# A two-layer graph attention kernel: layer 1's mask turned by DMA instead of TensorE, with a new order of TensorE's work

### What does this kernel compute?

```python
h = relu(layernorm(x))                     # layer 0, mask adj == 1 (entries here are 0 or 1)
e0 = leaky_relu(einsum('bid,bjd->bij', h * a_0, h), 0.2)
x = x + softmax(where(adj == 1, e0, -9e15), axis=-1) @ h
h = relu(layernorm(x))                     # layer 1, softmax over axis 1: over the rows i
hw = h @ W; s1 = hw @ a[:128]; s2 = hw @ a[128:]
e = leaky_relu(s1[:, :, None] + s2[:, None, :], 0.2)
x = x + elu(softmax(where(adj > 0, e, -9e15), axis=1) @ hw)
```

### What does the change do?

The mask rows go into a ring of four bf16 tiles, and a DMA transpose on SyncE's queue writes each of them, turned, into an SBUF tile of its graph (`mask_t`, three graphs). `turn_mask` on TensorE is gone, and `low` reads `mask_t`. TensorE's order in a slot becomes scores, turn, aggregate of the tile before, the h1, s1 and h0 rounds, mix, hw; in the first slots two score tiles are in flight, in `ps_score` and `ps_agg`. The products with W and with the two vectors of a are one matmul of 130 columns, and s1 is made by eight transposes of a broadcast column. Masks are made three tiles ahead in place of two, and the other engines' order follows TensorE's.

```diff
+FILL = LAG - 1
+MASK_AHEAD = 3
+ADJ_RING, EDGE_RING, Z_RING, PT_RING, N1_RING = 4, 4, 3, 2, 4
+HW_COLS = D + 2
...
-        no_edge = [sb(f"no_edge{i}", [P, T, N], BF16) for i in range(3)]
+        no_edge = [sb(f"no_edge{i}", [P, N], BF16) for i in range(EDGE_RING)]
+        mask_t = [sb(f"mask_t{i}", [P, T, N], BF16) for i in range(3)]
...
+        def scores_bank(m):
+            return ps_agg if m % 2 == 1 and m <= FILL else ps_score
...
+            def turn_mask(m):          # SyncE
+                b, t = divmod(m, T)
+                sp.wait_ge(mask_ready, m + 1)
+                after(sp, w1_ready, T * (b - 2))
+                sp.dma_start_transpose(mask_t[b % 3][:, :, t * P:(t + 1) * P],
+                                       no_edge[m % EDGE_RING][:, :]).then_inc(mask_turned[m % EDGE_RING], 16)
...
                 if n + MASK_AHEAD + ADJ_RING < G:
                     load_adj(n + MASK_AHEAD + ADJ_RING)
+                if n + MASK_AHEAD < G:
+                    turn_mask(n + MASK_AHEAD)
...
             def mask(m):               # GpSimd
                 pool.wait_ge(adj_loaded[m % ADJ_RING], 16 * (m // ADJ_RING + 1))
-                after(pool, mask_done, T * (b - 2))
-                pool.tensor_scalar(no_edge[b % 3][:, t, :], adj_in[m % ADJ_RING][:, :], -1.0, FAR,
+                after(pool, scores_done, m - EDGE_RING + 1)
+                after(pool, mask_turned[m % EDGE_RING], 16 * (m // EDGE_RING))
+                pool.tensor_scalar(no_edge[m % EDGE_RING][:, :], adj_in[m % ADJ_RING][:, :], -1.0, FAR,
                                    ALU.add, ALU.mult).then_inc(mask_ready, 1)
...
             def low(v):                # VectorE
-                dve.wait_ge(mask_done, v + 1)
+                if u == 0:
+                    for turned_ in mask_turned:
+                        dve.wait_ge(turned_, 16 * (T // EDGE_RING) * (b + 1))
                 dve.wait_ge(leaky1_ready, v + 1)
                 gate(gate_low)
                 nc.vector.tensor_tensor_reduce(
-                    out=n1[v % N1_RING][:, :], in0=ps_mask[:, :], in1=n1[v % N1_RING][:, :], scale=-1.0,
+                    out=n1[v % N1_RING][:, :], in0=mask_t[b % 3][:, u, :], in1=n1[v % N1_RING][:, :], scale=-1.0,
...
+            def products_hw(b):        # TensorE
+                wait_taken(("hw", b))
+                for t in range(T):
+                    ...
+                    ins = nc.tensor.matmul(out_, h1_t[:, t * P:(t + 1) * P], w_wide[:, :], start=True, stop=True)
+
+            def turn_s1(b):
+                pe.wait_ge(hw_tail_taken, b + 1)
+                pe.wait_ge(turn_taken, TAKEN["hw", b])
+                turn(("s1", b), lambda c: hw[b % 2][:, c, D:D + 1].to_broadcast([P, P]))
...
             for n in range(SLOTS):
                 v = n - LAG
-                if 1 <= n <= G:
-                    pe.wait_ge(y0_ready, n)
-                    turn(("y", n - 1), lambda c: z[(n - 1) % Z_RING][:, c * P:(c + 1) * P])
-                if n < G:
-                    scores(n)
+                if n <= FILL:
+                    if n >= 1:
+                        turn_y(n - 1)
+                    for m in score_tiles(n):
+                        scores(m)
+                else:
+                    for m in score_tiles(n):
+                        scores(m)
+                    if n <= G:
+                        turn_y(n - 1)
...
+                if 0 <= v - 1 < G:
+                    aggregate(v - 1)
...
-                if 0 <= v + 1 < G:
-                    turn_mask(v + 1)
-                if 0 <= v < G:
-                    aggregate(v)
```

More of the change, by code:

```diff
@@ L43, in graph_at, with score_tiles, list_rounds @@
     return b if rest == 0 and 0 <= b < B else None
[L46 to L68, removed]
+def score_tiles(n):
+    if n == 0:
+        return [0, 1]
+    m = n + 1 if n < FILL else n
+    return [] if n == FILL or m >= G else [m]
+def list_rounds():
     order = [("h0", 0)]
     for n in range(SLOTS):
-        order += rounds_before_mix(n) + rounds_after_mix(n)
-    return {what: k for k, what in enumerate(order)}
-ROUND = count_rounds()
+        if 1 <= n <= G:
+            order.append(("y", n - 1))
+        for what, slot in (("h0", TURN0_SLOT), ("h1", HW_SLOT), ("s1", S_SLOT), ("hw", HW_SLOT)):
+            b = graph_at(n, slot)
+            if b is not None and (what, b) != ("h0", 0):
+                order.append((what, b))
+    return order
+ROUNDS = list_rounds()
+ROUND = {what: k for k, what in enumerate(ROUNDS)}
+TAKEN, taken = {}, 0
+for round_ in ROUNDS:
+    taken += 0 if round_[0] == "y" else 2
+    TAKEN[round_] = taken
 def after(engine, sem, value):
@@ L133, in gat_kernel @@
         s2_08 = sb("s2_08", [P, T])
-        hw = sb("hw", [P, T, D])
+        hw = [sb(f"hw{i}", [P, T, HW_COLS]) for i in range(2)]
         n1 = [sb(f"n1_{i}", [P, N]) for i in range(N1_RING)]
@@ L148, in gat_kernel @@
         gate_dve = sb("gate_dve", [P, 1])
-        gate_top, gate_low = sb("gate_top", [P, 1]), sb("gate_low", [P, 1])
+        gate_top = [sb(f"gate_top{i}", [P, 1]) for i in range(2)]
+        gate_low = sb("gate_low", [P, 1])
         ps_score = ps("ps_score", [P, N])
@@ L177, in gat_kernel @@
         mask_ready = sem("mask_ready")
+        mask_turned = [sem(f"mask_turned{i}") for i in range(EDGE_RING)]
         scores_done = sem("scores_done")
@@ L194, in gat_kernel @@
         h_act_ready = [sem(f"h_act_ready{i}") for i in range(2)]
[L196 removed]
+        hw_tail_done = sem("hw_tail_done")
+        hw_tail_taken = sem("hw_tail_taken")
         s2_ready = sem("s2_ready")
[L198 removed]
         relu1_ready = sem("relu1_ready")
@@ L298, in _ @@
                     load_adj(m)
+                for m in range(MASK_AHEAD) if n == 0 else ():
+                    turn_mask(m)
                 if n + MASK_AHEAD + ADJ_RING < G:
                     load_adj(n + MASK_AHEAD + ADJ_RING)
+                if n + MASK_AHEAD < G:
+                    turn_mask(n + MASK_AHEAD)
                 b = graph_at(n, T)
@@ L410, in _ @@
                     normalise(x_sb[b % 2], h[b % 2], 0, b + 1, b + 1)
-                if n < G:
-                    below_top(n)
-                for v in relu1_tiles(n):
-                    leaky1(v)
+                for m in score_tiles(n):
+                    below_top(m)
             def general():
@@ L425, in _, with turned @@
         def _(act):
-            def turned(what, out_):
+            def turned(what, out_, scale=1.0):
                 act.wait_ge(turn_done, 2 * ROUND[what] + 2)
-                nc.scalar.activation(out_, ps_turn[:, BANK:N], ACT.Copy).then_inc(turn_taken, 1)
+                nc.scalar.activation(out_, ps_turn[:, BANK:N], ACT.Copy, scale=scale).then_inc(turn_taken, 1)
             def turned_h0(b):
@@ L445, in normalise, with relu0, exp0 @@
                 ins.then_inc(h_act_ready[layer], 1)
[L447 to L450, removed]
-                                     scale=-1.0).then_inc(prob_ready, 1)
[L452 to L460, removed]
+            def relu0(m):
+                act.wait_ge(scores_done, m + 1)
+                if m >= Z_RING:
+                    act.wait_ge(turn_done, 2 * ROUND["y", m - Z_RING] + 2)
+                nc.scalar.activation(z[m % Z_RING][:, :], scores_bank(m)[:, :], ACT.Relu,
+                                     scale=4.0).then_inc(relu0_ready, 1)
+            def exp0(m):
+                act.wait_ge(turn_done, 2 * ROUND["y", m] + 2)
+                after(act, mix_done, m - PT_RING + 1)
+                nc.scalar.activation(prob_t[m % PT_RING][:, :], ps_turn[:, :], ACT.Exp,
+                                     scale=-1.0).then_inc(prob_ready, 1)
             def relu1(v):
@@ L481, in _ @@
                 v = n - LAG
-                elu = graph_at(n, ELU_SLOT)
+                elu, s_now = graph_at(n, ELU_SLOT), graph_at(n, S_SLOT)
+                if n <= FILL:
+                    if n >= 1:
+                        exp0(n - 1)
+                    for m in score_tiles(n):
+                        relu0(m)
+                else:
+                    for m in score_tiles(n):
+                        relu0(m)
+                    if n <= G:
+                        exp0(n - 1)
+                if n == 0:
+                    act.wait_ge(w_t_done, 1)
+                    nc.scalar.activation(w_t[:, :], ps_mix[:, 0:P], ACT.Copy).then_inc(w_t_ready, 1)
+                if 0 <= v + 1 < G and s_now is None:
+                    relu1(v + 1)
                 if elu is not None:
@@ L489, in _ @@
                                              ACT.Relu, scale=-1.0).then_inc(elu_neg_ready, 1)
-                if 1 <= n <= G:
-                    exp0(n - 1)
                 if 0 <= v < G:
                     exp1(v)
[L494 to L499, removed]
+                b = graph_at(n, HW_SLOT)
                 if b is not None:
                     turned(("h1", b), h1_t[:, BANK:N])
[L502 to L510, removed]
```

(155 more changed lines are left out.)

88 lines of the change are left out of this document (38 added, 50 removed).

### What does the profiler show before the change?

How to read it: one execution, slowest core, us unless ns; L and a number is a source line. 1 busy time by engine, 2 the same in 40 slices (tenths; PEclk the granted TensorE clock), 3 DMA queues, 4 the chain that set the end, 5 groups by cost and what they waited for, 6 DMA issues and landing times. The chain is left out here.

```text
span 616.9 us, 10681 instructions
## 1 busy us (share of the span) xinstructions
PE 515.5 (84%) x3948; PEld 456.3 (74%) x4005; DVE 366.5 (59%) x1126; ACT 344.1 (56%) x466; POOL 357.0 (58%) x308
## 2 busy tenths in 40 slices
PE   0676769889998899889998899889997999887582
PEld 0465657789887888878897888788887888786582
DVE  1334443466667585867657585867577574756643
ACT  2233433575666664675557565666467557465662
POOL 5126442886467664776477664776477664563470
PEclk9999898999999999999989999999999999999988
DMA  8121232113312231323212230323212210100101
GB/s 275 70 69 68 70 103 69 61 44 103 103 36 70 71 109 61 103 67 92 83 35 69 96 110 35 103 70 104 69 36 89 84 35 2 34 1 1 36 1 36
DMA packets 26919, 42.74 MB, mean 69 GB/s; under 512 B 2160, under 2 KB 18672, under 8 KB 26864
## 3 DMA queue, kind: packets, MB, share of 16 engines
q1 hardware_dynamic: 26864, 42.02, 21.2%
HBM read 37.82 MB, written 4.19 MB: 68 GB/s over the span
## 5 line engine op out<-in xcount | busy, mean ns | idle before, releaser
L385 POOL TENSOR_TENSOR n<-n,s_fifth 128x1024 f32<-128x1024 f32 x64 | 151.5, 2373 | 42.9 <-ACT n L467 42.9
L380 POOL TENSOR_SCALAR z<-z,top 128x1024 f32<-128x1024 f32 x64 | 71.6, 1119 | 169.3 <-DVE top L632 168.6
L940 PE MATMUL ps_agg<-hw_scaled,n 128*128 128x128 f32 x1024 | 132.3, 284 | 24.2 <-DVE hw_scaled L664 19.9
L450 ACT ACTIVATE prob_t<-ps_turn 128x1024 f32<-128x1024 f32 x64 | 65.8, 1027 | 153.9 <-PE ps_turn L879 153.9
L940 PEld LDWEIGHTS ps_agg<-hw_scaled,n 128*128 128x128 f32 x1024 | 122.8, 196 | 28.3 <-issue 15.6
L919 PEld LDWEIGHTS ps_mix<-h,prob_t 128*128 128x128 f32 x1024 | 123.9, 192 | 10.9 <-issue 3.6
L919 PE MATMUL ps_mix<-h,prob_t 128*128 128x129 f32 x1024 | 125.4, 275 | 1.1 <-ACT prob_t L450 1.1
L632 DVE CUSTOM_DVE_ANT_0 z<-ps_score,z 128x1024 f32<-128x1024 f32 x64 | 78.1, 1220 | 66.4 <-issue 65.9
L879 PE MATMUL ps_turn<-ident,z 128*128 128x128 f32 x512 | 69.6, 279 | 36.0 <-POOL z L380 23.9
L473 ACT ACTIVATE n<-n,low 128x1024 f32<-128x1024 f32 x64 | 73.5, 1149 | 45.5 <-DVE low L653 41.4
L879 PEld LDWEIGHTS ps_turn<-ident,z 128*128 128x128 f32 x512 | 56.6, 142 | 43.6 <-POOL z L380 39.3
(11 more groups left out here) (84 smaller groups left out, 593.8 us busy)
## 6 DMA issues: line engine op xcount, KB each, us to landing
adj_in<-in_adj_dram SPq DMA_DIRECT2D x64, 512.0 KB, 3.3
x_sb<-in_x_dram SPq DMA_DIRECT2D x8, 512.0 KB, 4.1
out_dram<-y SPq DMA_DIRECT2D x8, 512.0 KB, 3.4
a_rel<-in_L_gnn_a_dram SPq DMA_DIRECT2D x4, 0.5 KB, 5.7
w_sb<-in_L_gnn_W_dram SPq DMA_DIRECT2D x1, 64.0 KB, 7.2
a_pair<-in_L_gnn_a_dram SPq DMA_DIRECT2D x2, 0.5 KB, 6.7
```

The costliest lines, as they stand in the source:

```text
L380: pool.tensor_scalar(z[n % Z_RING][:, :], z[n % Z_RING][:, :], -1.0, top0[b % 2][:, t:t + 1], ALU.mult, ALU.add).then_inc(y0_ready, 1)
L385: pool.tensor_tensor(n1[v % N1_RING][:, :], n1[v % N1_RING][:, :], s1_fifth[:, :], ALU.add).then_inc(leaky1_ready, 1)
L450: nc.scalar.activation(prob_t[n % PT_RING][:, :], ps_turn[:, :], ACT.Exp, scale=-1.0).then_inc(prob_ready, 1)
L940: ins = nc.tensor.matmul(ps_agg[:, c * P:(c + 1) * P], n1[v % N1_RING][:, c * P:(c + 1) * P], hw_scaled[v % 4][:, :], start=(u == 0 and c ...
```

### What were the times without the change?

| | before |
|---|---|
| median of 3 runs | 618.46 us (617.22 to 618.75) |
| profiled execution, its own time | 618.7 us |
| its span in the profile | 616.9 us |
| TensorE matmul busy | 515.5 us (84%) |
| TensorE weight load busy | 456.3 us (74%) |
| VectorE busy | 366.5 us (59%) |
| GpSimd busy | 357.0 us (58%) |
| ScalarE busy | 344.1 us (56%) |
| mean granted TensorE clock | 0.981 of full speed |
| DMA queue 1 | 42.02 MB, 21.2% of 16 engines' span |

### Faster or slower?

The edit cost 6.9% of the run time.

The changed kernel took 660.62 us (659.68 to 662.07, four runs) against 618.61 us, a ratio of 1.069 (95% interval 1.066 to 1.071). It is 42 us slower, where 560 us was forecast. The profiled execution took 659.68 us, with a span of 657.9 us and a mean granted clock of 0.900 (0.981 before).

The account below looks back on a forecast made before the run. The prediction took TensorE, busy 91.44 of 100 us in the steady stretch, as the limit. From 618.5 us it took 42 (slots with both layers), 10 (first twelve slots) and 6 (last 52 us): 560 us, between 542 and 625.

Parts of the forecast that it names:

- the slots that run both layers: Some 52 slots, each falling from 8.4 to about 7.6 us: 42 us less.
- TensorE is the limit: Steady stretch: TensorE busy 91.44 of 100 us; mask turns 0.63, s2 products 0.23, s1 products 0.10 leave: 0.96 us a slot.
- 0.15 us a slot given back to waits of the new order: Slots with both layers: waits that the new order doesn't hide take back 0.15 us of the 0.96 us a slot.
- The first twelve slots: Layer 0 alone, TensorE busy 36.63 of 47 us: two score tiles in flight win back about half the idle time, 10 us.
- The last stretch: Last 52 us, TensorE busy 31.93: no mask turns and aggregate one slot later take 6 us off.
- The transposes: On the DMA queue: a 256 KB mask tile needs 1.7 us at the load's rate, with more than three slots to land.
- The way to slower: DMA queue: transposes at five times the load's cost per byte, 8.3 us each, end near 745 us; slower overall 0.24.

### Why was the prediction wrong?

The main cause of the 42 us: VectorE's layer-norm steps had moved behind the sum that follows the mix, while GpSimd still takes its normalising, which needs them, ahead of below_top, which TensorE needs for the next turn. With these steps alone put back ahead of that sum, the changed kernel took 594.5 us instead of 660.6, and TensorE's wait for below_top fell from 80.8 to 19.1 us. The second cause: `low`, the masking step of layer 1 on VectorE, now reads both its operands from SBUF, and it and GpSimd's steps hold each other up. With one operand read from PSUM instead (the mask left out by that), the changed kernel took 644.8 us, and with both edits 567.1 us.

That 567.1 us lies near the 560 us of the forecast, but by luck: up to the first tile of layer 1 this kernel won 23.4 us, not the 10 forecast for the first slots; from there to tile 48 it won 19.3 us, where 42 were forecast for the slots that run both layers; behind that 8.8 us, not 6.

Point by point ("32 slots" are those from layer 1's tile 16 to its tile 48):

- **"TensorE is the limit", so what leaves TensorE leaves the slot (0.96 us).** This step failed. It read a busy share of 91 of 100 us as a bound. In the old order of the engines' work, with the mask turned by DMA and `low` kept off the second SBUF operand, the turns' removal brought 4.1 us in all (619.0 to 614.9). TensorE's busy time in 32 slots fell by 14.4 us and its idle time rose by 12.4 us. The turns had filled gaps in which TensorE now waits for other engines: over the whole kernel its wait for the scaled features ahead of the aggregate grew from 19.9 to 33.9 us, that for below_top from 23.9 to 31.0. Of the eight kinds of slot in a graph seven kept their length within 0.06 us. In one of 6.98 us, read in the trace, a chain through four engines sets the length: the turn of y, layer 0's exponential, layer 1's exponential and relu0 on ScalarE, `top`, below_top, and the next turn. The mask turn lay beside that chain.
- **0.15 us a slot given back to waits of the new order.** Mis-sized: slots went from 8.56 to 9.73 us, and TensorE's idle time in 32 of them from 22.8 to 59.9 us. The prediction followed TensorE's order and didn't follow GpSimd's program through one slot: whatever stands ahead of below_top there, and the VectorE step that it waits for, is on TensorE's path. Of the 66.1 us that the layer-norm steps give back when they stand ahead of the sum again, the two shifts alone give 43.6.
- **The operand of `low`.** Not in the sum at all. The diff shows it: `in0` goes from a PSUM tile to an SBUF tile while `in1` is in SBUF. Its size depends on what it meets: 15.8 us in the changed kernel, 27.4 once the layer-norm steps are put back, 41.0 in the old order, where `low` meets GpSimd's leaky sum and takes 2020 ns in place of 1220. The Trainium skill's page "SBUF — State Buffer", section "Who interferes with whom", says that a VectorE instruction with two SBUF inputs contends with a GpSimd instruction that reads SBUF, and calls the ports they share an exclusive lock. The trace of that kernel agrees: a `low` (1.22 us by itself) that began inside a GpSimd sum ended 1.09 us after it, and a GpSimd step of 1.04 us that began inside that `low` ended 0.91 us after it and took 1.91 us.
- **The first twelve slots, 10 us.** The direction was right and the size too small: layer 1's first tile starts 20.9 us earlier. Of these, 4.1 us lie ahead of the first `top`, and 16.8 behind it, where the early tiles follow each other at 4.5 us in place of 6.5. The second score tile is the likely cause of that; no run took it out alone.
- **The last stretch, 6 us.** Wrong: from tile 48 to the last tile layer 1 takes 85.4 us instead of 81.9. In the changed kernel with `low`'s operand in PSUM it takes 76.6 us, 5.3 less than before, so the operand cost more there than was won.
- **The transposes.** That they have time was right, though not by the price given: 1.7 us at the load's rate, where they land in 4.3 us (3.0 to 6.1). The prediction cited the Trainium skill's page "Advanced Engine Details and Errata", section "X-Bar Transpose (TRN2)", which calls such transposes as fast as regular DMAs; the trace differs, since a load of twice the bytes landed in 3.8 us beside them. The way to slower that the prediction named, transposes that cost 8.3 us each, didn't happen. The loss came from elsewhere.
- **The clock adds to it.** The prediction took TensorE's old rate for granted. In 32 slots TensorE ran 1708 records after the change against 1970 and was busy as long (251.4 and 251.1 us), at a mean granted clock of 0.88 against 0.99. Around one stretch of the changed kernel in which TensorE waits for below_top (from and to, length, busy times and records of TensorE, its weight loads, VectorE, ScalarE and GpSimd, granted clock, DMA share, GB/s):

```profile
268.00:272.40 4.40, 4.39 (x31) 3.45 (x30) 2.70 (x11) 2.31 (x4) 0.25 (x2) 1.00 0.00 0
272.40:277.10 4.70, 0.00 (x0) 0.00 (x0) 1.23 (x3) 1.02 (x1) 4.42 (x8) 0.71 0.06 16
277.10:280.40 3.30, 3.25 (x15) 3.25 (x16) 0.95 (x2) 1.24 (x2) 3.21 (x2) 0.50 0.86 219
```

TensorE is fully busy at full clock, then idle for 4.7 us, and then runs at 0.50, the 1.2 GHz level: the turn of y, 1.04 to 1.09 us in most slots of this trace, takes 1.97 us. With the layer-norm steps put back the busy time of 32 slots is 231.0 us at a clock of 0.98. So of the 38.1 us that these slots win, 17.8 are idle time and 20.3 are busy time, which fits the higher clock, as the number of records is nearly the same (1678).

What stays open: the new order with the mask turned on TensorE wasn't run, so what the order alone is worth against the kernel before isn't measured. The statistics and the spread of layer 0 were moved together, and their 22.6 us aren't split. The chain of a slot was read in the old order only.

### What carries over to other kernels?

When a diff reorders one engine, follow every other engine's program through one slot as well: a 0.14 us step that lands behind a long wait on one engine can hold a second engine's whole queue, and through it the busiest one. A busy share of 90% isn't yet a bound: follow one slot from a step to the same step of the next tile, and see which engines that chain runs through. Work taken off an engine beside the chain only widens the gap that it filled. When an operand moves between PSUM and SBUF, count the SBUF inputs of each VectorE instruction, and look at what GpSimd does at that moment.

### What did the runs show of the hardware?

A 256 KB mask tile transposed from SBUF to SBUF by DMA landed in 3.0 to 6.1 us, median 4.3, while a plain load of 512 KB in the same run took 3.8. Packets of the main queue took 37.2% of 16 engines' span of 657.9 us, against 21.2% of 616.9: 114 us of all engines more for 16.8 MB more, about 6.8 us a MB against 3.1 before. Plain loads still landed in 3.8 us (3.3 before), and but for 3.5 us before the first x tile no wait for a DMA stands among the waits, so no cost of this traffic shows here.

Very short VectorE instructions are held as well: the 128x4 shift took 0.14 us in one slot and 1.55 us in another, where it began inside a GpSimd sum and ended 0.02 us after it, and `hw_scaled`, 128x128 and 0.29 us alone, took 1.87 us when it began 0.56 us into a GpSimd sum and ended 0.09 us after it (mean 792 ns, 346 before). In the fastest of these kernels, at 567.1 us, it still took 843 ns, so that hold-up doesn't account for the loss.
